# Attention over a dense 0/1 adjacency: entries cast to bf16 by the transfer, a clamp on VectorE, and scores summed with the mask in PSUM

## The edit

The entries are now loaded by GpSimd with a conversion from int32 to bf16 in the transfer, into four slots of 128 x 2048. VectorE turns two slots at once into a mask with a minimum against 1.0, so the mask is 0/1, and ScalarE does this with Sign only for block 0. The masks go into a ring of six quarters. Of each 16 steps, 7 ("d" steps) go as before through VectorE. In the other 9, ScalarE writes the rectified score into the PSUM bank (`score`), TensorE accumulates the scaled mask on top of it, and ScalarE takes the exponential from PSUM. Steps have five banks instead of four and the sums share three. TensorE writes masks three steps ahead, ScalarE scores four steps ahead of its exponential. The products for empty rows go from TensorE to GpSimd (`empties`), the squares from ScalarE to GpSimd and VectorE.

```diff
-    MARGIN = 60.0
+    MARGIN = 80.0
     CH = 8
     NCH = NT // CH
     VA = 3
     VD = NT - VA * R * (NQ - 1)
-    LEAD = 4
     LAG = 1
...
+    QRING = 6
+    D_OF_16 = (0, 2, 4, 6, 9, 11, 13)
+    BANKS, LEAD, AHEAD = 5, 3, 4
...
-        adj_sb = sb("adj_sb", [P, R, QW], I32)
-        s_sb = sb("s_sb", [P, (NQ + 1) * R * QW], BF16)
+        adj_sb = sb("adj_sb", [P, R * QW], BF16)
+        s_sb = sb("s_sb", [P, QRING * R * QW], BF16)
...
-        mb = [psum(f"mb{i}", [P, 512]) for i in range(4)]
-        acc = psum("acc", [P, 4 * 512])
+        mb = [psum(f"mb{i}", [P, 512]) for i in range(BANKS)]
+        acc = psum("acc", [P, 3 * 512])
...
-        def signs_of(q, r, parity):
-            c = (q + (parity if q == NQ - 1 else 0)) * (R * QW) + r * QW
-            return s_sb[:, c:c + QW]
+        def mask_at(quarter, r, n=1):
+            c = (quarter % QRING * R + r) * QW
+            return s_sb[:, c:c + n * QW]
         def vd(t):
             return v[:, t, 0:D]
+        def bank_of(b, pair):
+            return (2 * b + pair) % 3 * 512
+        def is_d(g):
+            return g % 16 in D_OF_16
+        def d_upto(g):
+            return g // 16 * len(D_OF_16) + sum(k < g % 16 for k in D_OF_16)
+        def d_at(d):
+            return d // len(D_OF_16) * 16 + D_OF_16[d % len(D_OF_16)]
+        def a_upto(g):
+            return g - d_upto(g)
+        def wait_used(engine, quarter):
+            if quarter >= QRING:
+                engine.wait_ge(masked, d_upto((quarter - QRING + 1) * SQ))
+                engine.wait_ge(summed, a_upto((quarter - QRING + 1) * SQ))
+        def wait_mask(engine, item):
+            if item < NQ * R:
+                engine.wait_ge(signs_act, item + 1)
+            else:
+                engine.wait_ge(signs, (item - NQ * R) // 2 + 1)
...
+            def load(first, n):
+                for item in range(first, min(first + n, NB * NQ * R)):
+                    b, k, r = item // (NQ * R), item // R % NQ, item % R
+                    if item >= R:
+                        wait_mask(pool, item - R)
+                    G.dma_start(adj_sb[:, r * QW:(r + 1) * QW],
+                                adj[b * BLK + r * P:b * BLK + (r + 1) * P, k * QW:(k + 1) * QW]
+                                ).then_inc(adj_in[r], 16)
...
+            def empties(done):
+                pool.wait_ge(flag_ok, done)
+                if done == 1:
+                    pool.wait_ge(mu_out, 1)
+                chain(G.tensor_tensor(fm[:, :, :], over_tiles(musum[:, :]), over_rows(flag[:, (done - 1) % 2, :], DV),
+                                      ALU.mult))
+                pool.wait_ge(acc_out, 2 * done)
+                G.tensor_tensor(acc_sb[:, :, :], acc_sb[:, :, :], fm[:, :, :], ALU.add).then_inc(acc_ok, 1)
...
+                pool.wait_ge(vb_ok, done + 1)
+                G.tensor_tensor(sq[:, :, :], vb[:, :, :], vb[:, :, :], ALU.mult).then_inc(sq_ok, 1)
...
+            load(4, 16)
+            diagonals(0)
+            load(20, 4)
+            for b in range(NB):
+                item = (b + 1) * NQ * R
+                if b > 0:
+                    empties(b)
+                load(item + 8, 2)
+                if b > 0:
+                    weighted(b)
+                load(item + 10, 4)
+                if b > 0:
+                    root(b)
+                load(item + 14, 4)
+                if b > 0:
+                    finish(b)
+                load(item + 18, 4)
+                if b + 1 < NB:
+                    diagonals(b + 1)
+                load(item + 22, 2)
+            empties(NB)
+            weighted(NB)
+            root(NB)
+            finish(NB)
...
+            def sign(item):
+                r = item % R
+                act.wait_ge(adj_in[r], 16 * (item // R + 1))
+                nc.scalar.activation(mask_at(item // R, r), adj_sb[:, r * QW:(r + 1) * QW], ACT.Sign
+                                     ).then_inc(signs_act, 1)
+            def score(g):
+                b, j = g // ST, g % ST
+                act.wait_ge(a8_in[b % 2], b // 2 * 16 + 16)
+                if g < BANKS:
+                    act.wait_ge(bits_ok, 1)
+                elif is_d(g - BANKS):
+                    act.wait_ge(t_ok, d_upto(g - BANKS + 1))
+                else:
+                    act.wait_ge(exp_ok, g - BANKS + 1)
+                nc.scalar.activation(mb[g % BANKS][:, :], a8row[:, b % 2 * BLK:b % 2 * BLK + BLK], ACT.Relu,
+                                     bias=rbias[:, j:j + 1]).then_inc(score_ok, 1)
+            def exp_step(g):
+                j = g % ST
+                if is_d(g):
+                    act.wait_ge(t_ok, d_upto(g + 1))
+                    source, offset = t_sb[:, d_upto(g) % 3, :], bias[:, j:j + 1]
+                else:
+                    act.wait_ge(summed, a_upto(g + 1))
+                    source, offset = mb[g % BANKS][:, :], pbias[:, j:j + 1]
+                if g >= 4:
+                    act.wait_ge(pv_ok, g - 3)
+                nc.scalar.activation(p_sb[:, g % 4, :], source, ACT.Exp, bias=offset).then_inc(exp_ok, 1)
...
+            def act_block(b):
                 for j in range(ST):
...
+                    g = b * ST + j
+                    if b > 0 and j == TANH_AT:
                         tanh(b)
-                    exp_step(b, j)
+                    exp_step(g)
+                    if b > 0 and j in SAVE_AT:
+                        save_acc(b - 1, SAVE_AT.index(j))
+                    if g + AHEAD < NB * ST and not is_d(g + AHEAD):
+                        score(g + AHEAD)
...
+            def row_max(item, product=junk[:, :]):
+                k, r = item // R % NQ, item % R
+                V.tensor_tensor_reduce(product, mask_at(item // R, r), brow[:, k * QW:(k + 1) * QW], 1.0,
+                                       -1.0, ALU.mult, ALU.max, pm[:, r, k:k + 1]).then_inc(rowmax, 1)
+            def make_mask(item):
+                if item >= NB * NQ * R:
+                    return
+                r = item % R
+                for k in range(2):
+                    dve.wait_ge(adj_in[r + k], 16 * (item // R + 1))
+                wait_used(dve, item // R)
+                V.tensor_scalar(mask_at(item // R, r, 2), adj_sb[:, r * QW:(r + 2) * QW], 1.0, None, ALU.min
+                                ).then_inc(signs, 1)
+            maxima = [NQ * R]
+            def next_max(item):
+                if item < NB * NQ * R:
+                    wait_mask(dve, item)
+                    dve.wait_ge(rowmax, maxima[0])
+                    row_max(item)
+                    maxima[0] += 1
...
+            def step(g):
+                b, j, d = g // ST, g % ST, d_upto(g)
+                dve.wait_ge(masked, d + 1)
+                if d >= 3:
+                    dve.wait_ge(exp_ok, d_at(d - 3) + 1)
+                V.scalar_tensor_tensor(t_sb[:, d % 3, :], a8row[:, b % 2 * BLK:b % 2 * BLK + BLK], nb8[:, j:j + 1],
+                                       mb[g % BANKS][:, :], ALU.max, ALU.add).then_inc(t_ok, 1)
...
+            def dve_block(b):
+                finish = b > 0
+                dve.wait_ge(a8_in[b % 2], b // 2 * 16 + 16)
+                for k in range(NQ):
+                    for slot in range(len(D_OF_16)):
+                        step(b * ST + k * SQ + D_OF_16[slot])
+                        item = (b + 1) * (NQ * R) + 4 * k + 2
+                        if finish and (k, slot) == (0, 5):
+                            fin_den(b)
+                        if finish and (k, slot) == (1, 3):
+                            fin_squares(b)
+                        if finish and (k, slot) in ((1, 4), (1, 5)):
+                            fin_seed(b, slot - 4)
+                        if finish and (k, slot) == (2, 3):
+                            fin_norm(b)
+                        if finish and (k, slot) == (2, 6):
+                            fin_gain(b)
+                        if b + 1 < NB and (k, slot) == (3, 3):
+                            row_stats(b + 1, 0)
+                            row_stats(b + 1, 1)
+                        if b + 1 < NB and (k, slot) == (3, 4):
+                            row_stats(b + 1, 2)
+                        if slot in (0, 2, 4, 6):
+                            next_max(item + slot // 2)
+                        if slot in (1, 5):
+                            make_mask(item + 2 if slot == 1 else item + 4)
+                        if b == 0 and slot == 3 and k < 2:
+                            next_max(NQ * R + k)
...
+            for item in (NQ * R, NQ * R + 2):
+                make_mask(item)
...
+            for bank in mb[0:BANKS - 1]:
+                for r in range(R):
+                    last = T.matmul(bank[:, r * P:(r + 1) * P], identb[:, :], identb[:, :],
+                                    start=(r == 0), stop=True, skip_group_check=True)
+            last.then_inc(bits_ok, 1)
...
+            def mask_step(g):
+                b, j = g // ST, g % ST
```

(195 more changed lines are left out.)

210 lines of the change are left out of this document (39 added, 171 removed).

## What the kernel has to compute

```python
h = jnp.maximum(_layernorm(x, axis=-1), 0.0)
x_tan = _logmap0(h)                       # [8192, 128]
wh1 = x_tan @ a[:D]
wh2 = x_tan @ a[D:]
e = jax.nn.leaky_relu(wh1 + wh2.T, 0.2)   # [8192, 8192]
scores = jnp.where(adj > 0, e, -9e15)
attention = jax.nn.softmax(scores, axis=1)
out = x + _proj(_expmap0(attention @ x_tan))
```

## The kernel as it stood

| | |
|---|---|
| median of 3 runs | 1380.5 us (1380.42 to 1381.14) |
| profiled execution: its time, its span | 1381.31 us, 1379.5 us |
| TensorE matmul (PE) | 1299.3 us busy, 94% |
| TensorE weight load (PEld) | 1263.1 us busy, 92% |
| VectorE (DVE) | 1310.5 us busy, 95% |
| ScalarE (ACT) | 1226.1 us busy, 89% |
| GpSimd (POOL) | 221.4 us busy, 16% |
| DMA | 289.44 MB, mean 210 GB/s |
| mean granted TensorE clock | 0.986 |

### Profiler output for the unedited kernel

How to read it: one execution, slowest core, us unless ns; L and a number is a source line. 1 busy time by engine, 2 the same in 40 slices (tenths; PEclk the granted TensorE clock), 3 DMA queues, 4 the chain that set the end, 5 groups by cost and what they waited for, 6 DMA issues and landing times. The chain is left out here.

```text
span 1379.5 us, 32360 instructions
## 1 busy us (share of the span) xinstructions
PE 1299.3 (94%) x12738; PEld 1263.1 (92%) x12738; DVE 1310.5 (95%) x1952; ACT 1226.1 (89%) x1565; POOL 221.4 (16%) x318
## 2 busy tenths in 40 slices
PE   7759999999999999999999999999999999999996
PEld 7659999999989999998999999998999999899996
DVE  8899999999999999999999999999999999999763
ACT  5789899898989989898998989898998989899663
POOL 0000003021211202121210212121030212112011
PEclk9969999999999999999999999999999999999998
DMA  7686755766665566565666566666556666665000
GB/s 244 234 356 215 256 186 191 261 215 237 215 237 207 184 263 233 217 228 212 224 223 224 212 234 228 222 218 248 197 198 254 219 232 218 234 215 176 2 2 24
DMA packets 65560, 289.44 MB, mean 210 GB/s; under 512 B 5440, under 2 KB 30080, under 8 KB 32640
## 3 DMA queue, kind: packets, MB, share of 16 engines
q1 hardware_dynamic: 65408, 287.38, 57.7%
HBM read 283.12 MB, written 4.24 MB: 208 GB/s over the span
## 5 line engine op out<-in xcount | busy, mean ns | idle before, releaser
L765 PE MATMUL acc<-v,p_sb 128*128 128x129 f32 x8192 | 1137.2, 282 | 7.8 <-ACT p_sb L385 7.8
L765 PEld LDWEIGHTS acc<-v,p_sb 128*128 128x128 f32 x8192 | 994.9, 192 | 10.6 <-ACT p_sb L385 10.6
L385 ACT ACTIVATE p_sb<-t_sb,bias 128x512 f32<-128x512 f32 x1024 | 689.2, 715 | 97.5 <-DVE t_sb L619 60.9
L619 DVE SCALAR_TENSOR_TENSOR t_sb<-a8row,nb,mb 128x512 f32<-128x512 f32 x1024 | 709.8, 741 | 39.4 <-PE mb L751 28.1
L584 DVE CUSTOM_DVE_ANT_0 junk<-s_sb,brow 128x2048 bf16<-128x2048 bf16 x248 | 566.2, 2283 | 0.3 <-DMA brow<-b_rows_dram 0.3
L377 ACT ACTIVATE s_sb<-adj_sb,half 128x2048 bf16<-128x2048 int32 x256 | 509.6, 1990 | 21.5 <-PE mb L751 11.2
L751 PE MATMUL mb<-diag,s_sb 128*128 128x128 bf16 x4096 | 397.2, 220 | 30.8 <-DVE t_sb L619 22.3
L751 PEld LDWEIGHTS mb<-diag,s_sb 128*128 128x128 bf16 x4096 | 306.9, 98 | 60.7 <-DVE t_sb L619 43.0
L343 POOL TENSOR_TENSOR ob<-vb,fs 128x512 f32<-128x512 f32 x16 | 16.7, 1042 | 313.1 <-DVE fs L647 313.1
L313 POOL TENSOR_TENSOR diag<-identb,rs 128x512 bf16<-128x512 bf16 x16 | 16.7, 1041 | 304.8 <-DVE rs L612 304.8
L321 POOL TENSOR_TENSOR vb<-acc_sb,fs 128x512 f32<-128x512 f32 x16 | 16.7, 1042 | 252.4 <-DVE fs L624 252.4
(11 more groups left out here) (101 smaller groups left out, 265.7 us busy)
## 6 DMA issues: line engine op xcount, KB each, us to landing
adj_sb<-in_adj_dram SPq DMA_DIRECT2D x256, 1024.0 KB, 4.8
v<-in_x_dram SPq DMA_DIRECT2D x8, 512.0 KB, 7.2
a8row<-a_rows_dram SPq DMA_DIRECT2D x16, 256.0 KB, 5.1
xb<-in_x_dram SPq DMA_DIRECT2D x16, 256.0 KB, 3.4
out_dram<-ob SPq DMA_DIRECT2D x16, 256.0 KB, 2.2
brow<-b_rows_dram SPq DMA_DIRECT2D x4, 512.0 KB, 6.6
avec<-in_att_dram SPq DMA_DIRECT2D x2, 0.5 KB, 3.5
a_rows_dram<-tr_a SPq DMA_DIRECT2D x1, 32.0 KB, 3.8
```

What stands on the lines that cost most here:

```text
L385: nc.scalar.activation(p_sb[:, j % 4, :], t_sb[:, j % 4, :], ACT.Exp, bias=bias[:, j:j + 1]).then_inc(exp_ok, 1)
L619: V.scalar_tensor_tensor(t_sb[:, j % 4, :], a8row[:, b % 2 * BLK:b % 2 * BLK + BLK], nb8[:, j:j + 1], mb[j % 4][:, :], ALU.max, ALU.add).t ...
L765: last = T.matmul(sums_of(r, parity), p_sb[:, j % 4, r * P:(r + 1) * P], v[:, j, :], start=False, stop=True, skip_group_check=True)
```

## Timing with the edit

The edit saved 3.5% of the run time.

The kernel after takes 1331.92 us (median of 4 runs, 1331.58 to 1332.27) against 1380.82 us before. The ratio is 0.9645, 95% interval 0.9628 to 0.9662: 48.9 us faster.

What follows compares the result with a forecast made beforehand. The prediction took TensorE to bound the kernel after the change, at 76.5 us a block with VectorE and ScalarE close below. It summed 1380.5 - 37 + 3 = 1346 us, 8 in 10 between 1322 and 1378.

Steps and rivals of the forecast that it cites:

- The limit moves from VectorE to TensorE: Blocks but the last: VectorE, setting about 79.0 us a block, falls to 66 to 75 us, so TensorE limits.
- TensorE's floor of 74.9 us a block: Blocks: TensorE alone sets 1.17 us a step, 74.9 us a block, as both kinds of its products stay.
- A block of 76.5 us: Blocks after the change: 76.5 us each, so fifteen blocks save about 2.5 us each, 37 us.
- a reserve for two engines close below the limit and only three steps of lead: Blocks: VectorE at 66 to 75 us and ScalarE at some 69 us lift TensorE's 74.9 us to 76.5 us.
- The clamp, estimated at 1.2 to 2.3 us: VectorE, eight a block: each clamp of 128 x 4096 bf16 takes 1.2 to 2.3 us; no row prices it.
- Two clamps ahead of block 0 and a longer end, 3 us in all: Start and end: two clamps before block 0 and a longer chain of small operations give back some 3 us.
- The converting transfers might not keep up, some 1440 us: GpSimd's loads: 16 items miss a block, stretched to 83 us, about 1440 us; slower by over 0.2%: chance 0.10.
- the opening products: TensorE, each block: only the four opening products go with the change; no separate size given.

## Afterwards

### Why the prediction was right, and which of its sizes were off

**The limit moves from VectorE to TensorE: right, and the main cause of the 48.9 us.** Before, VectorE was busy 78.47 of the 79.23 us of a block. The change takes 36 of its 64 adds and puts in eight clamps, so it is busy 66.5 us, and TensorE's own 74.93 us become the pace. A block gets 4.30 us shorter. Halving VectorE's maxima in the old kernel, with nothing of the change in it, shortened a block by 2.73 us and gave 1338.7 us, 42 us less than before. Giving VectorE all the adds back in the new kernel made it 1566.7 us, at 90.9 us a block with VectorE busy 90.3 of them.

**TensorE's floor of 74.9 us a block: right.** The prediction took 1.17 us a step from the last block of the old kernel, where no items are prepared. The new blocks take 74.93 us. Four more fp32 products in each block of the new kernel cost 0.90 us a block and took it from 1331.9 to 1344.1 us, so TensorE had no slack.

**A block of 76.5 us: this step failed, by 1.57 us a block, and it made the forecast of 1346 us too high.** The prediction added a reserve for two engines close below the limit and only three steps of lead. Over 15 blocks that is 23.6 us. No such loss occurred: the fp32 products waited 0.4 us in the whole run, as VectorE with 66.5 us and ScalarE with 63.8 us (574.08 us in nine blocks) lay 8 and 11 us under TensorE. The reserve is real where VectorE comes level. With clamps that read int32 (and half of the entries left out) VectorE had 75.1 us and the block took 76.8 us; with 11 instead of 7 of 16 steps added by VectorE it had 78.3 us and the block took 82.0 us. With 74.93 us a block, and with 11 us given back at the start and the end in place of 3 us, the prediction's own sum comes to 1330.5 us. That it then comes so near is in part luck: the old block took 79.23 us and not 79.0 us, which makes 3.5 us over 15 blocks, and the slower first block took 4 us back.

**The clamp, estimated at 1.2 to 2.3 us: 1.24 us.** The upper end is about what it costs from int32, 2.35 us; a kernel with such clamps, and half of the entries left out, took 1358.4 us. So the conversion in the transfer earns its place by the speed of the clamp. The Trainium skill, "VectorE: DVE Perf Modes", section "Mode 4×_2P — both tricks at once", describes four results a cycle for a 16-bit operation with one tensor and a scalar. With the 0.96 GHz of the same page's section "Specifications" that is an estimate of 1.07 us for 4096 elements, and 2.13 us at two results a cycle. The trace's 1.24 us agrees with four, if the remaining 0.17 us is a fixed cost of an instruction.

**Two clamps ahead of block 0 and a longer end, 3 us in all: this term was mis-sized, 11.0 us.** The end gave back 2.8 us. The start gave back 8.2 us, and it was there before the two clamps began (3.2 us from 105.80 us on). The score row reached VectorE at 69.58 us instead of 60.63 us, behind converting loads that GpSimd had issued at 52.29 us, and so the first diagonal was made at 105.97 us instead of 97.09 us, 8.9 us later. Holding those loads back brought the row at 59.74 us, yet the kernel took 1336.0 us, 4.1 us more: the DMA engines' busy share was 0.99 and 1.07, and ScalarE then waited 14.71 us for entries. One difference to the old start is only argued: there SyncE issued the fifth load at 42.74 us, as soon as a slot was free, whereas GpSimd's loads stand behind its reduction over partitions, for which it waited until 52.01 us. A start with that order changed wasn't tried.

**The converting transfers might not keep up, some 1440 us: it didn't happen.** The software queue took 53.7% of 1330.0 us on 16 engines, 2.79 us for each of the 256 items. The plain queue of before took 57.7% of 1379.5 us, 3.1 us an item with all other loads in it. VectorE's clamps waited 3.4 us for entries in the whole run. Converting cost the DMA engines no visible time, though an item's load now landed 7.1 us after its issue instead of 4.8 us (medians). GB/s fell from 210 to 117 in the profile because it counts the bytes written; the bytes read stayed at 283 MB.

**What is left between the two mechanisms.** Of the 4.30 us a block, 2.73 us came with VectorE's relief alone (76.50 us a block when its maxima in the old kernel are halved). About 0.9 to 1.06 us is the price of the opening products that left TensorE (0.90 us for four like them in the new kernel; 14.8 us in 14 blocks for those of before). That leaves 0.5 to 0.7 us. With halved maxima TensorE still had gaps of 0.25 us a block, which the new kernel has not; the rest lies in its busy time, and which part of the change brought either wasn't separated.

### What to carry to other kernels

Compare each engine's work in one block with the block's own length. With one engine at 78.5 of 79.2 us and the next at some 76 us, taking 15 us of work off the first earned 2.7 us a block; after that the new limit's own work counted. Leave the engines under the limit some 10% below it: with VectorE 8 us (11%) below TensorE nothing was lost in the nine blocks, but level with it each block took 1.8 us more than the larger sum, and 3 us above it 3.7 us more. Make the format of a transfer serve the engine that reads it, if that one is near the limit: bf16 halved the clamp at no visible cost in busy time of the DMA engines. But count the start by itself: here large loads issued ahead of a small one, which everything waited for, brought it 9 us later, and the nine blocks show nothing of that.

### What the hardware showed that was not expected

GpSimd was busy 35.0 us a block after and 14.5 us before. Most of that is added work: 16 load issues of 0.555 us, which these sums count, are 8.8 us, and the operations for empty rows and the squares are 8.4 us. But operations that both kernels have changed their length too, and took 17.9 us a block instead of 13.5 us. Two of them in the nine blocks, before and then after:

```profile
L343 POOL TENSOR_TENSOR ob<-vb,fs 128x512 f32<-128x512 f32 x9 | 9.4, 1042 | 186.0 <-DVE fs L647 186.0
L345 POOL TENSOR_TENSOR ob<-ob,xb 128x512 f32<-128x512 f32 x9 | 31.1, 3459 | 0.7
```

```profile
L379 POOL TENSOR_TENSOR ob<-vb,fs 128x512 f32<-128x512 f32 x9 | 27.1, 3015 | 74.9 <-DVE fs L715 74.9
L381 POOL TENSOR_TENSOR ob<-ob,xb 128x512 f32<-128x512 f32 x9 | 11.5, 1276 | 0.7
```

One is now three times as long and the other about a third, with the same work. So the length goes by what runs beside it. The timeline of the kernel after shows short ones beside a maximum and a clamp of VectorE:

```profile
746.14 0.20 POOL L369 TENSOR_TENSOR fs<-fs 128x4 f32<-128x4 f32 x1
746.30 2.28 DVE L627 CUSTOM_DVE_ANT_0 junk<-s_sb,brow 128x2048 bf16<-128x2048 bf16 x1
746.42 2.22 POOL L370 TENSOR_TENSOR fs<-con,fs 128x4 f32<-128x4 f32 x1
...
752.56 1.22 DVE L638 TENSOR_SCALAR s_sb<-adj_sb 128x4096 bf16<-128x4096 bf16 x1
752.66 1.18 POOL L370 TENSOR_TENSOR fs<-con,fs 128x4 f32<-128x4 f32 x1
```

The same operation on 128x4 (L370) takes 0.20 us at its shortest. Started inside the maximum or the clamp, it ends only when they end. It works the other way too: with 11 of 16 steps added by VectorE a maximum took 3.42 us instead of 2.28 us, beside a GpSimd product over 516 columns that took 1.07 us. The Trainium skill, "SBUF — State Buffer", section "Who interferes with whom", says that VectorE shares a pair of ports with GpSimd as an exclusive lock, and that a VectorE operation with two SBUF inputs contends with a GpSimd operation that reads SBUF; the rows of the maximum, which has two such inputs, agree. For an operation with one input, such as the clamp, the section names the modes that use both ports, and the row of the clamp agrees with that. In the nine blocks of the kernel after no time was lost by it that shows, as TensorE was busy throughout.
